# Degrees of the gathered groups by one matmul with a column of ones as the stationary operand

## The chip, the cores and the metric

The kernel runs on one core of a Trainium2 chip. The metric is device microseconds of one execution, from launch to end; the median of several runs counts.

## What is computed

One layer of a graph network on 6250 nodes of 256 features and 200000 edges (`src`, `dst`, sorted by `dst`). The part that matters here is the mean over the neighbours: each node receives the sum of the sparse rows (the 32 largest of 256 features) of the nodes its edges come from, divided by its number of edges, its degree.

```python
h_self, h_neigh = feat @ W_self, feat @ W_neigh
h_sparse = _maxk(h_neigh, 32)
summed = segment_sum(h_sparse[src], dst, num_segments=n)
deg = segment_sum(ones(E), dst, num_segments=n)
gnn = h_self + summed / maximum(deg, 1.0)[:, None]
x = x + gnn + mix(xn)          # linear attention with a gate
x = x + ffn(layernorm(x))      # on the half of the rows with the largest weights
```

## The kernel before

Nodes are handled in 50 tiles of 125. A first stage (to about 260 us) normalises x, computes the neighbour features, keeps the 32 largest of each row and stores the rows as two f16 halves of 256 (a value and what it lacks, times 4096). A short second stage prepares the attention. The third, to about 1600 us, is the one of the change: 50 **positions**, one per tile, written out one after the other. A search for the median weight and a feed-forward over the chosen rows follow.

In a position a tile's `total` (125 x 512, in bank 0 or 4 in turn) is summed in PSUM. There are two ways:

- 41 tiles are **gathered**. Edges come in chunks of 128 and groups of four chunks. POOL gathers each chunk's 128 source rows into a ring of 8 groups by an indirect DMA (L719), as soon as TensorE has freed the slot. VectorE (DVE) builds the group's one-hots, 128 x 4 x 125, in one operation (`visit`, L1445; up to 8 groups ahead). TensorE multiplies, for each chunk, one-hot by rows (125 x 512, L1057) and then the same one-hot by two columns of ones (L1058), which gives the degrees as a column of PSUM bank 7. A position has 5 to 15 groups.
- 9 tiles are **dense** (positions 8, 13, 18, 23, 28, 32, 37, 42, 46). Their edges are so many that they are counted first: `count` makes one-hots of the low part of the source and of a key (DVE, L1461 and L1462, 125 and 500 columns), TensorE multiplies them (L1044), and ACT brings the counts to SBUF (`counts16`). This is done in the gathered positions ahead, up to 48 chunks in each. In the dense position TensorE multiplies 50 blocks of counts by a table of all rows (L1104) and by ones (L1105).

The order on each engine is written out by hand, and semaphores join them. TensorE in position n: front (the gate's hidden layer L1013, projection L1030 and L1033, attention L1019, gate L1025), opening of `total` and of the degree sum with zeros (L1095, L1096), gathered or dense matmuls, closing (L1108, L1109), then the position's counts. It starts the front once DVE has made the `mix` of the position (L1436). DVE: one-hots of position n, then `row_chain` of position n - 1 (L1489 to L1517: neighbour mean, base, layer norm, router weight), the counts of position n, `base_x` and `base_p` (L1545, L1548), the gate's product (L1432), `mix` (L1436); then it waits for `total` and evacuates it:

```python
dve.wait_ge(s_agg, one)
dve.tensor_scalar(col["deg"][:], deg_sum[:, 0:1], 1.0, None, ALU.max).then_inc(s_deg, 1)
c = st.mark(dve.tensor_copy(junk, total[:, 0:C]))
dve.wait_ge(s_deg, one)
b = st.mark(dve.reciprocal(col["rdeg"][:], col["deg"][:]))
st.after(c)
dve.scalar_tensor_tensor(out=agg_sum, in0=total[:, C:2 * C], scalar=1.0 / LO_SCALE,
                         in1=junk, op0=ALU.mult, op1=ALU.add).then_inc(s_aggfree, 1)
```

These are L1553, L1554, L1556 and L1558. TensorE waits for `s_deg` and `s_aggfree` before it opens the sums of the next position. `row_chain` begins with the product of `agg_sum` and the reciprocal degree (L1489).

Of the kernel before, what the change touches and what calls it, by code (L numbers as in the profile page):

```python
# [59 lines left out]
def build(nc, x_d, src_d, dst_d, w_self_d, w_neigh_d, wqkv_d, wproj_d, bproj_d, ln_g_d, ln_b_d, wg1_d, bg1_d,  # L60
# [104 lines left out]
    with ExitStack() as ctx:  # L165
        def sb(name, shape, dt=F32):
            return ctx.enter_context(nc.sbuf_tensor(name, shape, dt))

        def sem(name):
            return ctx.enter_context(nc.semaphore(name))  # L170
# [8 lines left out]
        class Region:  # L179
# [184 lines left out]
        mv = sb("mv", [T, 2])  # L364
        col = {n: sb("col_" + n, [T, 1]) for n in (
            "rstd", "deg", "rdeg", "w", "cnt", "pos", "sgn", "goal", "bit", "thr", "need")}
        best = sb("best", [T, 1], I32)
        accept = sb("accept", [T, 1], I32)

# [53 lines left out]
        s_out = sem("s_out")  # L423
        s_rowout = [sem("s_rowout0"), sem("s_rowout1")]

        s_lag = sem("s_lag")
        s_hot, s_hot_free, s_counts, s_evac = (sem(n) for n in ("s_hot", "s_hot_free", "s_counts", "s_evac"))
        s_table, s_staged, s_tables = sem("s_table"), sem("s_staged"), sem("s_tables")

# [8 lines left out]
        ROUNDS_D = 10  # L438
        CANDS = 2 ** DIGIT - 1
        STEPS_A = (BODY // 2) * 2 * 2 * (TOPK // 8) + 2  # L440
        STEPS_B = 3
        STEPS_C = 7 * 3
        STEPS_D = 6

# [13 lines left out]
        def positions(position):  # L458

            for n in range(NT):  # L460
                position(Place(n))
# [34 lines left out]
        def count_bank(k):  # L496
            return bank[(1, 6)[k % 2]][0:T, 0:KEYS]

        deg_sum = bank[7][0:T, 0:2]
        hg_sum = bank[2][0:GH, 0:T]  # L500
        oT_sum = bank[2][:, T:T + KC * T].rearrange("p (k t) -> p k t", k=KC)
        gateT_sum = bank[3][:, 0:KC * T].rearrange("p (k t) -> p k t", k=KC)
# [398 lines left out]
        def _(pe):  # L901
# [145 lines left out]
            def visit(t, g, release, total):  # L1047

                slot = pe.snap((g % RING) * SLOT_RING)
                visited = pe.snap(g + t)  # L1050
                pe.wait_ge(s_landed, g + 1)
                hot = pe.snap((visited % HOT) * SLOT_HOT)
                pe.wait_ge(s_oh, visited)
                for s in range(GC):
                    onehot_s = part(hot_bytes, HOT, SLOT_HOT, hot, s * T * 2, T * 2).bitcast(F16)
                    row_s = part(ring_bytes, RING, SLOT_RING, slot, s * 2 * C * 2, 2 * C * 2).bitcast(F16)
                    m = pe.matmul(total, onehot_s, row_s, start=False, stop=False, skip_group_check=True)  # L1057
                    d = pe.matmul(deg_sum, onehot_s, ones16[:], start=False, stop=False, skip_group_check=True)  # L1058
                d.then_inc(s_oh_free, 1)
                if release:  # L1060
                    m.then_inc(s_slot_free, 1)
# [7 lines left out]
            mix_open(0, 0)  # L1069
            pe.wait_ge(s_mix, 1)  # L1070
            mix_hidden(1, 0, 1)
            ends = Ends(pe)
            def position(at_):
                n = at_.n
                total = agg_bank(at_)

                def gathered(g0, g1, finals):
                    with pe.If(g1 > g0):
                        with pe.Fori(g0, g1) as g:
                            visit(finals, g, True, total)  # L1080
                    visit(finals, g1, False, total)

                if n:
                    pe.wait_ge(s_pfree, n)
                mine = None if at_.dense else ends.enter(at_)
                ends.look_ahead(at_)
                pe.wait_ge(s_hgpre, n + 2)
                pe.wait_ge(s_mix, n + 1)
                mix_hidden(n + 2, (n + 2) // TURNS, (n + 2) % TURNS)
                project(n, n % TURNS, n + 1)  # L1090
                mix_open(n + 1, (n + 1) % TURNS, n + 1, n + 2)
                if n:
                    pe.wait_ge(s_aggfree, n)
                    pe.wait_ge(s_deg, n)
                pe.matmul(total[:, 0:2], zeros16[:, 0:T], zeros16[:, 0:2], start=True, stop=False, skip_group_check=True)  # L1095
                pe.matmul(deg_sum, zeros16[:, 0:T], zeros16[:, 0:2], start=True, stop=False, skip_group_check=True)  # L1096
                if not at_.dense:
                    gathered(*mine)
                else:
                    pe.wait_ge(s_evac, (at_.tile + 1) * NW)  # L1100
                    pe.wait_ge(s_table, 32 * TABLE_PARTS)
                    with pe.If(dense > 0):
                        for b in range(NT):
                            pe.matmul(total, counts16[:, b, :], table[:, b, :], start=False, stop=False, skip_group_check=True)  # L1104
                            pe.matmul(deg_sum, counts16[:, b, :], ones16[0:T, :], start=False, stop=False, skip_group_check=True)  # L1105
                    with pe.If(general > 0):
                        gathered(*ends.enter_general(at_))
                pe.matmul(total[:, 0:2], zeros16[:, 0:T], zeros16[:, 0:2], start=False, stop=True, skip_group_check=True)  # L1108
                pe.matmul(deg_sum, zeros16[:, 0:T], zeros16[:, 0:2], start=False, stop=True,  # L1109
                          skip_group_check=True).then_inc(s_agg, 1)  # L1110
                for unit in at_.units:
                    count(unit)

            positions(position)

            pe.wait_ge(s_cnt, 1)
            pe.matmul(bank[0][0:T, 0:1], ones[0:T, 0:T], col["cnt"][:], start=True, stop=True).then_inc(s_tot, 1)
# [65 lines left out]
        def _(dve):  # L1183
# [296 lines left out]
            def row_chain(at_):  # L1480

                n, u, half, tile = at_.n, at_.n % 2, at_.half, at_.tile
                x3 = rowbuf[:, u, 0:C]
                st = Places(dve, s_step, [n * 3 + v for v in (1, 2, 3)])
                st.n = STEPS_B
                dve.wait_ge(s_aggfree, n + 2)
                st.after(STEPS_B - 1)
                dve.wait_ge(s_pfree, n + 1)
                a = st.mark(dve.scalar_tensor_tensor(out=x2, in0=agg_sum, scalar=col["rdeg"][:, 0:1], in1=base_p,  # L1489
                                                     op0=ALU.mult, op1=ALU.add))  # L1490
                st.after(a)
                a = st.mark(dve.bn_stats(bn6[:], x2))
                st.after(a)
                a = st.mark(dve.bn_aggr(mv[:], bn6[:]))
                st.after(a)
                a = st.mark(dve.tensor_scalar(shifted, mv[:, 1:2], EPS, None, ALU.add))
                st.after(a)
                a = st.mark(dve.tensor_scalar(halved, shifted.bitcast(I32), 1, None, ALU.logical_shift_right))
                st.after(a)
                a = st.mark(dve.tensor_scalar(root.bitcast(I32), halved, -1.0, float(0x5f3759df), ALU.mult, ALU.add))  # L1500
                st.after(a)
                for three in (3.0, 12.0, 768.0):
                    a = st.mark(dve.tensor_scalar(square, root, root, shifted, ALU.mult, ALU.mult))
                    st.after(a)
                    a = st.mark(dve.scalar_tensor_tensor(out=root, in0=square, scalar=three, in1=root, op0=ALU.subtract, op1=ALU.mult))
                    st.after(a)
                a = st.mark(dve.tensor_scalar(col["rstd"][:], root, -1.0 / 8192, None, ALU.mult))
                st.after(a)
                dve.wait_ge(s_rowout[u], (half + 1) * 32)
                a = st.mark(dve.tensor_scalar(x3, x2, mv[:, 0:1], col["rstd"][:, 0:1], ALU.subtract, ALU.mult))  # L1510
                st.after(a)
                a = st.mark(dve.tensor_tensor_reduce(out=junk, in0=x3, in1=wr, scale=1.0, scalar=0.0, op0=ALU.mult,
                                                     op1=ALU.add, accum_out=col["w"][:]))
                b = st.mark(dve.tensor_tensor(rowbuf[:, u, C:2 * C], x2, x3, ALU.add))
                st.after(a)
                st.mark(dve.tensor_scalar(w_all[:, tile:tile + 1], col["w"][:], br[:, 0:1], None, ALU.add))
                a = st.mark(dve.tensor_scalar(rowbuf[:, u, 2 * C:2 * C + 1], col["w"][:], br[:, 0:1], None, ALU.add))  # L1517
                st.after(a)
                dve.sem_inc(s_res, 1)
                assert st.n == STEPS_C, st.n  # L1520

            def position(at_):
# [17 lines left out]
                for unit in at_.units:  # L1540
# [9 lines left out]
                mix(two)  # L1550
                ends.look_ahead(at_)
                dve.wait_ge(s_agg, one)
                dve.tensor_scalar(col["deg"][:], deg_sum[:, 0:1], 1.0, None, ALU.max).then_inc(s_deg, 1)  # L1553
                c = st.mark(dve.tensor_copy(junk, total[:, 0:C]))  # L1554
                dve.wait_ge(s_deg, one)
                b = st.mark(dve.reciprocal(col["rdeg"][:], col["deg"][:]))  # L1556
                st.after(c)
                dve.scalar_tensor_tensor(out=agg_sum, in0=total[:, C:2 * C], scalar=1.0 / LO_SCALE,  # L1558
                                         in1=junk, op0=ALU.mult, op1=ALU.add).then_inc(s_aggfree, 1)
                assert st.n == STEPS_B and b == STEPS_B - 1  # L1560

            positions(position)
            row_chain(Place(NT - 1))
# [152 lines left out]
```

## Time and profile before

| | |
|---|---|
| median of 3 runs | 1860.35 us (1857.66 to 1860.99) |
| the profiled execution | 1855.6 us, span 1853.5 us |
| TensorE (PE) busy | 1454.9 us, 78% |
| weight loads (PEld) | 932.0 us, 50% |
| VectorE (DVE) | 1294.9 us, 70% |
| GpSimd (POOL) | 1168.2 us, 63% |
| ScalarE (ACT) | 292.7 us, 16% |
| mean granted clock of TensorE | 0.864 |

The profile is of one execution. A share of busy time is an average over stages with different limits. Matmuls overlap, so the time of one (409 ns for 512 columns) is longer than the time from one to the next, and a stretch divided by its matmuls tells the latter. PEclk is the granted clock as a share of 2.4 GHz. A line of a wait names what the engine waited for last. Positions are told apart by the order of their lines in the trace; position 27 ends at 1136 us, position 46 at 1554 us.

### The profile page before, as it was taken

How to read it: one execution, taken by the hardware profiler on the slowest of the kernel's cores; microseconds unless marked ns; L12 is line 12 of the kernel's file. 1: busy time of each engine (PE TensorE's matmuls, PEld its weight loads, DVE VectorE, ACT ScalarE, POOL GpSimd, SP SyncE). 2: the span in 40 equal slices, each digit the busy share in tenths (PEclk: the TensorE clock that was granted, in tenths of full speed). 3: DMA queues.
4: the chain of work that ended last, by engine and by line, in shares of the span. 5: the costliest groups of instructions: out<-in, count | busy, mean ns of one | idle time of the engine just before them, and what ended most of it. 6: DMA issues, size and time to landing. Idle time of an engine off the chain costs nothing.

```text
span 1853.5 us, 29676 instructions
## 1 busy us (share of the span) xinstructions
PE 1454.9 (78%) x6995; PEld 932.0 (50%) x6995; DVE 1294.9 (70%) x4748; ACT 292.7 (16%) x764; POOL 1168.2 (63%) x1260
## 2 busy tenths in 40 slices
PE   2699637676665698798798988989899898339998
PEld 1355336354443454455555655555556556225666
DVE  4999996375776669869679696968869595751111
ACT  1354312000000011111111111111111120002211
POOL 3155557777777777777777777776757674224122
PEclk9799958677776699799899998989899898659999
DMA  9122226355553444344444445343534443314000
GB/s 207 51 81 72 65 66 176 103 141 138 142 142 111 113 128 124 112 130 124 127 129 121 132 121 141 106 138 91 137 106 118 118 115 98 77 37 110 17 23 25
DMA packets 128612, 199.87 MB, mean 108 GB/s; under 512 B 37596, under 2 KB 89643, under 8 KB 128510
## 3 DMA queue, kind: packets, MB, share of 16 engines
q0 software_dynamic: 53616, 131.54, 25.9%
q10 hardware_dynamic: 45176, 47.09, 9.0%
q1 hardware_dynamic: 29718, 20.03, 4.7%
q8 instruction: 45, 0.74, 0.2%
q14 instruction: 57, 0.47, 0.1%
HBM read 162.33 MB, written 35.71 MB: 107 GB/s over the span
## 4 chain that ended last, share of the span: by engine, by line
PE 34%; DVE 25%; POOL 18%; issue 14%; DVEq 3%; DMA 3%; SPq 1%; POOLq 0%; ACT 0%
POOL ring L719 18%; PE bank L1104 7%; DVE region_k L1462 6%; DVE region_k L1461 6%; PE bank L1151 5%; PE bank L1165 4%; PE bank L1057 3%; PE bank L1044 3%; DMA ring<-rows_d,stage 2%; PE bank L958 2%; PE bank L1030 2%; DVEq L1445 1%; DVE region_r L1346 1%; PE bank L1033 1%; PE bank L992 1%
## 5 line engine op out<-in xcount | busy, mean ns | idle before, releaser
L719 POOL DMA_INDIRECT ring<-rows_d,stage x928 | 981.3, 1057 | 347.4 <-issue 271.0
L1057 PE MATMUL bank<-ring,region_v 128*125 x1084 | 355.3, 451 | 139.6 <-SPq L588 138.8
L1461 DVE TENSOR_SCALAR region_k<-iota,region_k 128x125 f16<-128x125 f16 x978 | 302.5, 309 | 123.1 <-PE bank L1044 113.8
L1044 PE MATMUL bank<-region_k 128*125 128x500 f16 x978 | 351.9, 437 | 34.0 <-DVE region_k L1462 16.0
L1462 DVE TENSOR_SCALAR region_k<-iota,region_k 128x500 f16<-128x500 f16 x978 | 359.9, 368 | 0.0
L1057 PEld LDWEIGHTS bank<-ring,region_v 128*125 x1084 | 162.4, 150 | 250.8 <-issue 183.1
L1044 PEld LDWEIGHTS bank<-region_k 128*125 128x125 f16 x978 | 141.5, 147 | 234.4 <-DVE region_k L1462 167.2
L1445 DVE SCALAR_TENSOR_TENSOR region_v<-iota,tile_start,dstT 128x500 f16 x271 | 198.2, 739 | 38.1 <-issue 22.9
L1058 PE MATMUL bank<-ones,region_v 128*125 128x2 f16 x1084 | 188.7, 174 | 0.0
L874 ACT ACTIVATE region_k<-bank 125x500 f16<-125x500 f32 (+1 forms) x117 | 67.7, 579 | 672.1 <-PE bank L1044 669.9
L1058 PEld LDWEIGHTS bank<-ones,region_v 128*125 x1084 | 166.0, 153 | 0.0
L1104 PE MATMUL bank<-region_r,region_k 125*125 125x512 f16 x450 | 124.6, 409 | 0.0
L743 POOL DMA_INDIRECT out_dram<-region_r,region_v x24 | 28.5, 1189 | 125.5 <-DVE region_r L1690 121.8
L691 POOL CAST region_r<-region_r 125x256 f16<-125x256 f32 x50 | 25.0, 500 | 116.7 <-DVE region_r L1350 115.1
L958 PE MATMUL bank<-region_r 128*125 128x512 f32 x200 | 96.4, 605 | 0.0
L1151 PE MATMUL bank<-region_k,region_v 128*128 128x500 f32 (+1 forms) x224 | 86.8, 546 | 1.4 <-DVE region_k L1670 1.4
L1165 PE MATMUL bank<-region_v,region_k 128*125 128x256 f32 x400 | 87.3, 379 | 0.0
L1013 PE MATMUL bank<-region_v,wg1g 128*64 128x125 f32 x208 | 39.3, 321 | 55.6 <-DVE region_v L1436 36.8
L1165 PEld LDWEIGHTS bank<-region_v,region_k 128*125 128x125 f32 x400 | 74.7, 188 | 10.8
L1104 PEld LDWEIGHTS bank<-region_r,region_k 125*125 125x125 f16 x450 | 61.8, 137 | 34.8
L1030 PE MATMUL bank<-region_v 128*125 128x256 f32 x200 | 76.1, 517 | 0.0
L1105 PE MATMUL bank<-ones,region_k 125*125 125x2 f16 x450 | 75.2, 167 | 0.0
(307 smaller groups left out, 1939.0 us busy)
## 6 DMA issues: line engine op xcount, KB each, us to landing
ring<-rows_d,stage POOLq DMA_INDIRECT x928
kept_d<-region_v ACTq DMA_DIRECT2D x50, 252.0 KB
region_v<-xT_d ACTq DMA_DIRECT2D x53, 125.0 KB
xT_d<-region_r ACTq DMA_DIRECT2D x51, 125.0 KB, 2.0
rows_d<-region_r SPq DMA_DIRECT2D x50, 125.0 KB
region_k<-in_x_dram ACTq DMA_DIRECT2D x50, 125.0 KB
out_dram<-region_v ACTq DMA_DIRECT2D x50, 125.0 KB
region_v<-in_x_dram SPq DMA_DIRECT2D x5, 1120.0 KB
```

The source lines that it names most:

```text
L719: pool.indirect_dma_start(out=ring[:, c, :], out_offset=None, in_=rows_d, in_offset=bass.IndirectOffsetOnAxis(ap=stage[:, c:c + 1], axis=0 ...
L958: m = pe.matmul(bank[1 + s % 2][0:T, :], xT[:, s % 2, k * T:(k + 1) * T], wkv[:, k, :], start=(k == 0), stop=(k == KC - 1))
L1030: pe.matmul(p_sum, xTc[:, turn, k * T:(k + 1) * T], w_self[:, k, :], start=(k == 0), stop=False)
L1044: m = pe.matmul(out, lo, key, start=(c == WINDOW_AT[unit.window]), stop=(c + 1 == WINDOW_AT[unit.window + 1]))
L1057: m = pe.matmul(total, onehot_s, row_s, start=False, stop=False, skip_group_check=True)
L1058: d = pe.matmul(deg_sum, onehot_s, ones16[:], start=False, stop=False, skip_group_check=True)
L1104: pe.matmul(total, counts16[:, b, :], table[:, b, :], start=False, stop=False, skip_group_check=True)
L1151: m = pe.matmul(up_bank(n)[:, 0:wide], w1[:, k, n * 128:(n + 1) * 128], x3T[:, g % 2, k, 0:wide], start=(k == 0), stop=(k == KC - 1))
L1165: m = pe.matmul(y_pair(h)[:, u % 2, :], hid[:, g % 2, n, u * T:(u + 1) * T], w2[:, n, :], start=(n == 0), stop=(n == NH - 1))
L1445: dve.scalar_tensor_tensor(out=part(hot_bytes, HOT, SLOT_HOT, hot, 0, SLOT_HOT).bitcast(F16).rearrange("p (a t) -> p a t", a=GC), in0=iota ...
L1461: dve.tensor_scalar(lo, iota[:, 0:T], lo_staged[:, at, u:u + 1], None, ALU.is_equal)
L1462: dve.tensor_scalar(key, iota[:, 0:KEYS], key_staged[:, at, u:u + 1], None, ALU.is_equal).then_inc(s_hot, 1)
```

## The change

The degrees of a group are summed by one matmul in place of four: the column of ones is the stationary operand and the group's four one-hots, 500 columns side by side, are the moving one. The result is a row of 500 on one partition of bank 7, four partial degrees for each of 125 nodes. In dense positions four blocks of counts go together in the same way (13 matmuls for 50 blocks). DVE folds the row to 125 values (`tensor_reduce`) in place of the maximum; `s_deg` tells of the fold. TensorE turns the row into a column by a matmul with a single contraction row, after the front of the next position (`turn_degrees`, also once after the last position), into a spare column of bank 5. The maximum and the reciprocal move to the start of `row_chain`, behind a wait for the turn (`s_degc`).

```diff
-        deg_sum = bank[7][0:T, 0:2]
+        deg_row = bank[7][0:1, 0:GC * T]
+        deg_col = bank[5][0:T, C:C + 1]
...
                     m = pe.matmul(total, onehot_s, row_s, start=False, stop=False, skip_group_check=True)
-                    d = pe.matmul(deg_sum, onehot_s, ones16[:], start=False, stop=False, skip_group_check=True)
+                d = pe.matmul(deg_row, ones16[:, 0:1], part(hot_bytes, HOT, SLOT_HOT, hot, 0, SLOT_HOT).bitcast(F16),
+                              start=False, stop=False, skip_group_check=True)
                 d.then_inc(s_oh_free, 1)
...
+            def turn_degrees(n):
+                pe.wait_ge(s_deg, n)
+                pe.matmul(deg_col, row_deg[0:1, 0:T], ones[0:1, 0:1], start=True, stop=True).then_inc(s_degc, 1)
+
...
                 if n:
                     pe.wait_ge(s_aggfree, n)
-                    pe.wait_ge(s_deg, n)
+                    turn_degrees(n)
                 pe.matmul(total[:, 0:2], zeros16[:, 0:T], zeros16[:, 0:2], start=True, stop=False, skip_group_check=True)
-                pe.matmul(deg_sum, zeros16[:, 0:T], zeros16[:, 0:2], start=True, stop=False, skip_group_check=True)
+                pe.matmul(deg_row[:, 0:2], zeros16[:, 0:1], zeros16[:, 0:2], start=True, stop=False, skip_group_check=True)
...
                             pe.matmul(total, counts16[:, b, :], table[:, b, :], start=False, stop=False, skip_group_check=True)
-                            pe.matmul(deg_sum, counts16[:, b, :], ones16[0:T, :], start=False, stop=False, skip_group_check=True)
+                            if b % GC == GC - 1 or b == NT - 1:
+                                first = b // GC * GC
+                                pe.matmul(deg_row[:, 0:(b + 1 - first) * T].rearrange("p (a t) -> p a t", t=T), ones16[0:T, 0:1],
+                                          counts16[:, first:b + 1, :], start=False, stop=False, skip_group_check=True)
...
             positions(position)
+            turn_degrees(NT)
...
                 dve.wait_ge(s_aggfree, n + 2)
-                st.after(STEPS_B - 1)
+                dve.wait_ge(s_degc, n + 1)
+                a = st.mark(dve.tensor_scalar(col["deg"][:], deg_col, 1.0, None, ALU.max))
+                st.after(a)
+                a = st.mark(dve.reciprocal(col["rdeg"][:], col["deg"][:]))
+                st.after(a)
                 dve.wait_ge(s_pfree, n + 1)
...
                 dve.wait_ge(s_agg, one)
-                dve.tensor_scalar(col["deg"][:], deg_sum[:, 0:1], 1.0, None, ALU.max).then_inc(s_deg, 1)
+                dve.tensor_reduce(row_deg[:], deg_row.rearrange("p (a t) -> p t a", t=T), AX_X, ALU.add).then_inc(s_deg, 1)
                 c = st.mark(dve.tensor_copy(junk, total[:, 0:C]))
-                dve.wait_ge(s_deg, one)
-                b = st.mark(dve.reciprocal(col["rdeg"][:], col["deg"][:]))
                 st.after(c)
```

The remaining lines declare the new tile `row_deg` and the semaphore, close the degree sum in its new shape, and count one mark less in `STEPS_B` (the mark of L1516 goes with it).

## Rows read from the trace of the kernel before

**Rows 1.** POOL's gathers (L719) by stretches: from:to us, length, busy (count), PEclk, DMA share, GB/s.
```profile
305.00:1136.00 831.00, 645.47 (x609) 0.85 0.46 126
...
1194.00:1560.00 366.00, 239.83 (x228) 0.91 0.41 114
1560.00:1594.00 34.00, 24.73 (x24) 0.89 0.50 132
```

**Rows 2.** Waits: POOL from 1194 to 1594 us, TensorE from 1120 to 1140 (total us, times, longest).
```profile
POOL ring L719 <- PE bank L1057: 65.3, 18, 20.0
...
PE bank L1057 <- SPq L588: 3.4, 1, 3.4
```

**Rows 3.** Stretches: length, busy of PE, PEld, DVE, ACT, POOL (counts), clock, DMA; then L1489 alone.
```profile
1158.10:1229.50 71.40, 64.17 (x296) 36.53 (x296) 67.05 (x250) 13.34 (x39) 53.26 (x50) 0.93 0.39 113
1229.50:1253.30 23.80, 20.56 (x129) 15.54 (x130) 7.09 (x29) 2.55 (x11) 13.37 (x14) 0.86 0.52 142
...
1158.10:1229.50 71.40, 1.43 (x3) 0.93 0.39 113
```

**Rows 4.** Timeline of DVE, position 30 into 31: start us, length us, engine, line.
```profile
1206.81 0.15 DVE L1553 TENSOR_SCALAR col_deg<-bank 125x1 f32<-125x1 f32 x1
1206.88 0.42 DVE L1554 COPY region_v<-bank 125x256 f32<-125x256 f32 x1
1207.21 0.15 DVE L1556 RECIPROCAL col_rdeg<-col_deg 125x1 f32<-125x1 f32 x1
1207.33 0.43 DVE L1558 SCALAR_TENSOR_TENSOR region_k<-bank,region_v 125x256 f32<-125x256 f32 x1
1208.07 0.74 DVE L1445 SCALAR_TENSOR_TENSOR region_v<-iota,tile_start,dstT 128x500 f16 x1 [0.31 <-issue]
...
1213.88 0.15 DVE L1496 TENSOR_SCALAR region_v<-mv 125x1 f32<-125x1 f32 x1
1214.07 0.15 DVE L1498 TENSOR_SCALAR region_v<-region_v 125x1 int32<-125x1 int32 x1
```

**Rows 5.** Waits of DVE from 1158 to 1554 us.
```profile
DVE col_deg L1553 <- PE bank L1109: 46.0, 4, 13.1
```

**Rows 6.** Stretches of one line: L1104 in position 37, L1044 in position 2 (PE, PEld).
```profile
1345.54:1359.24 13.70, 13.70 (x50) 6.84 (x50) 1.00 0.55 157
...
450.01:455.08 5.07, 5.07 (x25) 3.29 (x24) 1.00 0.28 78
```

**Rows 7.** Groups by line, DVE: shapes and count, busy us, mean ns, idle before.
```profile
L1355 DVE TENSOR_TENSOR region_r<-region_r,region_k 125x1280 f32<-125x1280 f32 x10 | 14.9, 1488 | 1.3 <-DVE region_r L1355 1.3
...
L1213 DVE TENSOR_REDUCE small<-region_k 128x1 f32<-128x1664 f32 x1 | 1.9, 1886 | 0.0
...
L1225 DVE TENSOR_REDUCE bcol<-region_r 51x1 f32<-51x392 f32 x1 | 0.6, 553 | 0.0
```

**Rows 8.** Timeline: gate matmuls in position 39, a one-column fp32 matmul with its reader.
```profile
1392.02 0.63 PE L1025 MATMUL bank<-hgT,wg 65*128 65x125 f32 x4
...
1600.44 0.58 PE L1117 MATMUL bank<-col_cnt,ones 125*125 125x1 f32 x2 [6.39 <-DVE region_v L1569]
1601.06 0.16 DVE L1571 TENSOR_SCALAR col_pos<-bank 125x1 f32<-125x1 f32 x1 [0.67 <-PE bank L1117]
```

**Rows 9.** Timeline, position 39: the opening on TensorE and the row chain's start on DVE.
```profile
1392.48 0.17 PE L1095 MATMUL bank<-zeros 128*125 128x2 f16 x1
...
1391.28 0.48 DVE L1489 SCALAR_TENSOR_TENSOR region_v<-region_k,col_rdeg 125x256 f32<-125x256 f32 x1
```

**Rows 10.** Stretches, TensorE alone: the fronts of positions 37 and 38 (PEclk behind the count).
```profile
1339.40:1345.45 6.05, 6.05 (x24) 0.60 0.73 209
1359.43:1363.17 3.74, 3.74 (x27) 1.00 0.00 0
```

**Rows 11.** Timeline of DVE: two steps of a count in position 31.
```profile
1218.48 0.26 DVE L1461 TENSOR_SCALAR region_k<-iota,region_k 128x125 f16<-128x125 f16 x1
...
1218.90 0.50 DVE L1461 TENSOR_SCALAR region_k<-iota,region_k 128x125 f16<-128x125 f16 x1
```

More of the change, by code:

```diff
@@ L366, in build @@
             "rstd", "deg", "rdeg", "w", "cnt", "pos", "sgn", "goal", "bit", "thr", "need")}
+        row_deg = sb("row_deg", [1, T])
         best = sb("best", [T, 1], I32)
@@ L424, in build @@
         s_rowout = [sem("s_rowout0"), sem("s_rowout1")]
-        s_lag = sem("s_lag")
+        s_lag, s_degc = sem("s_lag"), sem("s_degc")
         s_hot, s_hot_free, s_counts, s_evac = (sem(n) for n in ("s_hot", "s_hot_free", "s_counts", "s_evac"))
@@ L440, in build @@
         STEPS_A = (BODY // 2) * 2 * 2 * (TOPK // 8) + 2
-        STEPS_B = 3
+        STEPS_B = 2
         STEPS_C = 7 * 3
@@ L1108, in position @@
                 pe.matmul(total[:, 0:2], zeros16[:, 0:T], zeros16[:, 0:2], start=False, stop=True, skip_group_check=True)
-                pe.matmul(deg_sum, zeros16[:, 0:T], zeros16[:, 0:2], start=False, stop=True,
+                pe.matmul(deg_row[:, 0:2], zeros16[:, 0:1], zeros16[:, 0:2], start=False, stop=True,
                           skip_group_check=True).then_inc(s_agg, 1)
@@ L1515, in row_chain @@
                 st.after(a)
-                st.mark(dve.tensor_scalar(w_all[:, tile:tile + 1], col["w"][:], br[:, 0:1], None, ALU.add))
+                dve.tensor_scalar(w_all[:, tile:tile + 1], col["w"][:], br[:, 0:1], None, ALU.add)
                 a = st.mark(dve.tensor_scalar(rowbuf[:, u, 2 * C:2 * C + 1], col["w"][:], br[:, 0:1], None, ALU.add))
@@ L1559, in position @@
                                          in1=junk, op0=ALU.mult, op1=ALU.add).then_inc(s_aggfree, 1)
-                assert st.n == STEPS_B and b == STEPS_B - 1
+                assert st.n == STEPS_B
             positions(position)
```

## The prediction

> **What bounds the kernel now.** I read the gather line of POOL by stretches first, then the waits of POOL and TensorE, then DVE by stretches, and last the instructions of one position.
>
> The stage of the positions runs from about 305 to 1595 us. POOL issues 928 gathers in it, and up to 1136 us it does nothing else: 609 in 831 us, 1.36 us each; from 1194 to 1560 us it needs 1.61 us each, and the last 24 again 1.42 us [rows 1]. What slowed it in between is in the waits: after 1194 us POOL stood 65.3 us because no ring slot was free, while TensorE last waited for a landed group in position 27, 3.4 us [rows 2], and then not before 1565 us. So the gathers set the pace up to position 27, positions 28 to 46 are set by something else, and the last three (47 to 49) wait for gathers that were held back.
>
> That something is VectorE. From the end of dense position 28 to the end of position 31 it is busy for 67.05 of 71.40 us; in the dense position behind it only for 7.09 of 23.80 [rows 3]. The pattern repeats three times with 4, 4 and 3 row chains, 14 in all (the row shows the first three), each time followed by a dense position. In the 14 positions the degree maximum follows the mix on DVE directly, so the aggregate was long ready; DVE has one unbroken chain from there: evacuation, one-hots, row chain, counts, base, gate, mix. A microsecond added to DVE there moves the end by one. In the four dense positions of this part DVE waits 46.0 us for TensorE, at most 13.1 [rows 5].
>
> **The change, part by part.**
>
> *TensorE, dense.* A pair (512 columns, then 2 columns) takes 13.70 us / 50 = 0.274 us at full clock; 25 count matmuls of 500 columns, each with its own 125-column weights, take 5.07 us, so 0.21 each and 0.216 for 512 columns [rows 6]. The small matmul thus costs 0.058. New: 50 x 0.216 + 12 x 0.21 + 0.11 = 13.43 us, a gain of 0.27 per dense position. The Trainium skill (TensorE: Matmul & The Clock Gate, Back-to-back issue gap) puts a matmul of up to 64 columns at a floor of about 25 ns, which speaks against the change: the fifty would then be worth only 1.25 us against 2.6 added, and the total below would be some 8 us higher. The rows show 0.274 for the pair, not 0.241, so I keep the row.
>
> *TensorE, gathered.* Per group 4 x 0.274 = 1.10 before, 4 x 0.216 + 0.21 = 1.07 after: nothing, and DVE or the gathers cover it in all gathered positions.
>
> *TensorE, turn.* One fp32 matmul with a single contraction row; four such passes of the gate take 0.63 with the tail of the last [rows 8], so 0.2 us. Its wait for the folded row costs nothing: DVE folds at the start of its chain and TensorE reaches the turn after a front of at least 3.74 us [rows 10]. In the five dense positions 28 to 46 this sums to 5 x (0.2 - 0.27) = -0.3 us.
>
> *DVE, evacuation.* Before: maximum at 1206.81, copy 0.07 later, last step at 1207.33, 0.45 after the copy [rows 4]. The reciprocal lies inside the copy's latency, so taking it out of there gains nothing; the maximum gains 0.07. The fold of 500 values on one partition is not in the trace. Folds of 392 and 1664 values take 0.553 and 1.886 us [rows 7], that is 0.14 plus 1.05 ns per value, so 0.67; the issue of the next overlaps the last 0.08. Net: 0.59 - 0.07 = 0.52 us. Ends: 0.553 (the 392 fold) below, and 1.49 above, a DVE operation on 1280 values [rows 7], should 125 short strided sums cost more than one long one. I take 0.67, as the one-hot build, also 125 x 4, takes 0.74.
>
> *DVE, row chain.* Maximum and reciprocal now stand ahead of it, each waiting for the one before; dependent one-column steps follow each other at 0.19 us [rows 4]: 0.38 us. So 0.90 us per position, and 14 x 0.90 = 12.6.
>
> *The new wait.* The row chain now waits for the turn, and behind it on DVE stand the chain, the position's counts, base, gate and mix, for which TensorE's next front waits. In position 39 TensorE opens the total at 1392.48, but DVE began the row chain at 1391.28 [rows 9]. The turn goes just before the opening; its result reaches DVE after about 0.42 us (the four passes of 0.63 less two), or 0.62 as the one-column matmul at 1600.44 shows [rows 8]. DVE comes 0.52 later than before, so the wait there is 1.20 + 0.42 - 0.52 = 1.1. By the same subtraction five others of the 14 wait (34, 36, 40, 44, 45; opening 0.5 to 0.7 behind): 3.5 us together, between 2.2 and 4.7 with a latency of 0.2 or 0.62. The other eight find the result ready.
>
> In dense positions the wait is long, some 9 us, as there are no one-hots ahead of the row chain. DVE's 13.1 us of idle time covers it; base, gate and mix then end some 6 us before the dense matmuls. Without that cover each would cost up to 9 us.
>
> *Up to position 27.* 0.9 us in each of positions 24 to 26, 2.7, stays under the 3.4 us that TensorE waits in 27 [rows 2]; before that the landings cover it. In 47 to 49 the held-back gathers do.
>
> *After position 49* nothing covers: 0.9. No DMA and no POOL or SP step is added, dropped or moved.
>
> Sum: 12.6 + 3.5 + 0.9 - 0.3 = 16.7 us. The profiled execution took 1855.6 us (span 1853.5), the median of the runs is 1860.35, 0.26% more. So 1872.3 against the profile, and **1877.0** against the median.
>
> **Rivals.**
>
> *Dear fold.* At 1.49 us the fold adds 0.82 x 15 = 12.3: 1889. For it: nothing in the trace is strided and short like this. Against: the time of the two folds is linear in the values.
>
> *No change.* If the gathers set the pace to the end, only the last chain counts, 0.9 us: 1861. Against: the 65.3 us of POOL's waits. It holds if DVE's added time is under what POOL leaves it, and after position 27 POOL leaves nothing.
>
> *The clock.* A front of TensorE (first gate matmul to opening) that follows waiting for counts took 6.05 us at 0.60 of the clock, a mixture of 1.2 and 2.4 GHz; one that follows 50 dense matmuls 3.74 us at 1.00 [rows 10]. The Trainium skill (same page, What's actually happening) says that the slow state is the default and activity lifts it; the rows agree. If the 500-column matmuls kept the engine at 2.4 GHz, the four slow dense fronts would give back some 9 us and the turn would come in time (3.5): 1864. Against: in the counts ahead of these fronts nothing changes. The opposite, all ten fronts behind counted positions slow, adds some 4 us: 1881.
>
> *Faster: fewer collisions.* A count step of DVE takes 0.26 us alone and 0.50 where a gather is issued [rows 11], so 0.24 per collision; 197 gathers (50 in the stretch shown) fall into the four DVE-bound stretches. If the longer chain shifted them into the dense positions, each would give 0.24 back; with 85 of them the 16.7 are outweighed by another 3.7, 1857. Against: gathers follow the slots that visits free, just ahead of the counts, and that order stays.
>
> **How the numbers follow.** A measurement tells about 0.2%, 3.7 us, from no change. Forecast 0.62, between 1874 (fold of 0.553: 1.8 less; waits of 2.2: 1.3 less) and 1882 (waits of 4.7, slow fronts); dear fold 0.14; clock 0.11, half of it within 0.2% and half above; no change 0.06; faster 0.07, which also holds what I don't see. Faster 0.07, same 0.11, slower 0.82. The range, 1864 to 1891, takes in the clock and the dear fold and leaves out no change and faster.
>
> **What would show it.** Right: the fold at 0.6 to 0.75 us 50 times; row chains 1.0 to 1.4 us after the last one-hot has started; position times between 29 and 46 longer by 0.9 us, by 1.3 to 2 where DVE waits for the turn; 13.4 us for dense matmuls; more of POOL's waits for slots than 65.3 us, by some 13. Wrong: DVE's time in the 14 positions unchanged, fewer of POOL's waits, a fold over 1 us, fronts at full clock, or lateness that reaches position 27.

## The result, and the profile after

The changed kernel took **1911.31 us** (median of 8 runs, 1909.31 to 1914.46) against 1859.01 for the kernel before in the same comparison: ratio 1.0282, 95% interval 1.0264 to 1.0299. That is 52 us more; the prediction was 16.7 more, and its range ended at 1891. The sign was right, the size was three times too small. The profiled execution took 1915.84 us.

The page of the kernel after, its head and the group of the fold (columns: line, engine, operation, shapes and count, busy us, mean ns, idle time before and what ended it):

```profile
span 1913.7 us, 27955 instructions
...
PE 1546.8 (81%) x5949; PEld 845.1 (44%) x5949; DVE 1334.3 (70%) x4798; ACT 293.6 (15%) x764; POOL 1155.5 (60%) x1260
...
L1568 DVE TENSOR_REDUCE row_deg<-bank 1x125 f32<-1x500 f32 x50 | 33.3, 665 | 91.2 <-PE bank L1119 90.5
```

TensorE has fewer instructions than before and is busier. The fold, a size that no row of before showed, is 0.665 us long. Most of the idle time in front of it is DVE waiting for the closing matmul (L1119): that is the dense positions. POOL's waits after 1194 us (engine, line, what it waited for: us in all, times, longest) are the row that answers to [rows 2]:

```profile
POOL ring L721 <- PE bank L1059: 100.3, 8, 25.9
```

65.3 had become 100.3: the gathers are further from being the bound. Whatever costs 52 us is on the side of TensorE and VectorE.

The first clue is one dense position, number 37. From the start of its opening (1382.77) to the start of its last closing matmul (1399.67) it takes 16.90 us; in a window of that length, the total matmuls alone (from:to, length, busy of PE and of PEld with counts, clock, DMA share, GB/s):

```profile
1382.85:1399.75 16.90, 13.57 (x50) 5.77 (x50) 1.00 0.34 95
```

16.90 us at full clock. Before it was 13.70 for the fifty pairs alone [rows 6] and 13.86 from the opening to the last closing matmul, whose lines are:

```profile
1345.45 0.17 PE L1095 MATMUL bank<-zeros 128*125 128x2 f16 x1
...
1359.31 0.20 PE L1109 MATMUL bank<-zeros 128*125 128x2 f16 x1
```

The prediction said 13.43 for the matmuls. And in the kernel after TensorE's weight loads stand still in front of each degree matmul and behind it (timeline of PEld in that position: start us, length us, line, operation, idle before):

```profile
1384.02 0.08 PEld L1114 LDWEIGHTS bank<-region_k,ones 125*1 125x1 f16 x1 [0.39 <-issue]
1384.33 0.62 PEld L1111 LDWEIGHTS bank<-region_r,region_k 125*125 125x125 f16 x4 [0.22 <-issue]
1385.33 0.08 PEld L1114 LDWEIGHTS bank<-region_k,ones 125*1 125x1 f16 x1 [0.38 <-issue]
1385.64 0.62 PEld L1111 LDWEIGHTS bank<-region_r,region_k 125*125 125x125 f16 x4 [0.23 <-issue]
```

The 512-column matmuls among themselves follow each other at 0.216 us, but the one-column load starts 0.308 us after the start of the matmul in front of it (1383.714 to 1384.022 in the trace), and the next 125-column load 0.302 after the start of the degree matmul. I read this as a load that waits until the matmul in front has left the array. Before, every stationary operand in this stream had 125 columns, and a load started within 0.03 us of the start of the matmul in front: loads ran ahead of the matmuls.

To see where the rest came from, I set the instants at which VectorE evacuates each position against those of the profile before, and split the sum by kind of position. One execution against one: the two profiled ones differ by 60 us where the medians differ by 52, so some 8 us are chance, and the table doesn't show where; 3.4 us of the 60 lie behind position 49 and outside it.

| added, us | after | 125 columns | fold and moved steps alone |
|---|---|---|---|
| up to position 28 | 27.6 | 13.1 | 8.2 |
| 14 gathered positions, 29 to 45 | 15.6 | 11.9 | 12.8 |
| dense 32, 37, 42, 46 | 13.9 | -2.2 | 0.0 |
| 47 to 49 | -0.3 | -1.6 | -0.4 |

(The two columns on the right are kernels of the next section.) The second line is what I forecast, 12.6 and 3.5, in part by luck (see below). The first and the third were to be nothing.

### The profile page after: what moved, and what is told of

It is laid out like the page before. It is cut to its first block, busy times and chain, and to the rows that moved or that the text cites. A ratio compares the mean times of both kernels' runs of the same rounds, so it can differ in the third digit from the quotient of the medians.

```text
span 1913.7 us, 27955 instructions
## 1 busy us (share of the span) xinstructions
PE 1546.8 (81%) x5949; PEld 845.1 (44%) x5949; DVE 1334.3 (70%) x4798; ACT 293.6 (15%) x764; POOL 1155.5 (60%) x1260
## 4 chain that ended last, share of the span: by engine, by line
PE 35%; DVE 33%; issue 13%; POOL 11%; DVEq 4%; DMA 3%; SPq 1%; POOLq 0%; ACTq 0%; ACT 0%
POOL ring L721 10%; DVE region_k L1472 8%; DVE region_k L1473 8%; PE bank L1111 6%; PE bank L1162 5%; PE bank L1176 4%; PE bank L1059 3%; PE bank L1032 2%; PE bank L1114 2%; PE bank L960 2%; DVEq L1456 2%; PE bank L1035 2%; PE bank L1021 2%; DMA ring<-rows_d,stage 2%; DVE region_r L1357 1%
## 5 line engine op out<-in xcount | busy, mean ns | idle before, releaser
L721 POOL DMA_INDIRECT ring<-rows_d,stage x928 | 968.4, 1044 | 420.7 <-issue 274.2
L1059 PE MATMUL bank<-ring,region_v 128*125 x1084 | 315.6, 417 | 103.1 <-SPq L590 102.8
L1046 PE MATMUL bank<-region_k 128*125 128x500 f16 x978 | 346.0, 418 | 28.0 <-DVE region_k L1473 6.7
L1046 PEld LDWEIGHTS bank<-region_k 128*125 128x125 f16 x978 | 133.6, 139 | 230.0 <-DVE region_k L1473 176.7
L1059 PEld LDWEIGHTS bank<-ring,region_v 128*125 x1084 | 134.4, 142 | 208.9 <-issue 170.4
L1060 PE MATMUL bank<-region_v,ones 128*1 x271 | 106.9, 395 | 0.0
L1568 DVE TENSOR_REDUCE row_deg<-bank 1x125 f32<-1x500 f32 x50 | 33.3, 665 | 91.2 <-PE bank L1119 90.5
L1683 DVE COPY region_k<-bank 128x500 f32<-128x500 f32 (+1 forms) x14 | 8.1, 618 | 93.7 <-PE bank L1152 93.7
L1060 PEld LDWEIGHTS bank<-region_v,ones 128*1 128x1 f16 x271 | 21.5, 79 | 115.4 <-issue 115.4
```

The source lines that it names most:

```text
L721: pool.indirect_dma_start(out=ring[:, c, :], out_offset=None, in_=rows_d, in_offset=bass.IndirectOffsetOnAxis(ap=stage[:, c:c + 1], axis=0 ...
L1046: m = pe.matmul(out, lo, key, start=(c == WINDOW_AT[unit.window]), stop=(c + 1 == WINDOW_AT[unit.window + 1]))
L1060: d = pe.matmul(deg_row, ones16[:, 0:1], part(hot_bytes, HOT, SLOT_HOT, hot, 0, SLOT_HOT).bitcast(F16), start=False, stop=False, skip_grou ...
```

## The experiments

**The stationary operand.** Theory 1 was that the array is set up anew when the size of the stationary operand changes; its rivals were VectorE's longer chain and the small stationary operand as such. The kernel "wide" gives the degree matmuls, opening and closing 125 columns of ones (or zeros); the result then stands in 125 equal rows, of which row 0 is folded. Nothing else changes.

```diff
-        ones16 = sb("ones16", [128, 2], F16)
+        ones16 = sb("ones16", [128, T], F16)
+        DEG_COLS = T
+        deg_rows = bank[7][0:DEG_COLS, 0:GC * T]
...
-                d = pe.matmul(deg_row, ones16[:, 0:1], part(hot_bytes, HOT, SLOT_HOT, hot, 0, SLOT_HOT).bitcast(F16),
+                d = pe.matmul(deg_rows, ones16[:, 0:DEG_COLS], part(hot_bytes, HOT, SLOT_HOT, hot, 0, SLOT_HOT).bitcast(F16),
```

> The degree matmuls, their opening and their closing use a stationary operand of 125 columns in place of 1; the fold and the turn stay. Theory 1 (a change between a stationary operand of 125 columns and one of 1 makes TensorE load the weights only when the matmul before is through, some 0.09 us each way): dense matmuls 13.4 us in place of 16.9, a gathered group 1.08 us in place of 1.31, time 1872 to 1880, which leaves the 16 us that VectorE's fold, its two moved steps and the turn were forecast to cost. Theory 2 (the 500-column matmul itself or VectorE's chain and its wait for the turn carry the 52 us): dense 16.9 us again, time 1905 to 1912.

Measured: 1878.35 us, ratio 1.0106 (1.0083 to 1.0129), as theory 1 had it. Two kernels with only that one number changed, to 64 and to 66:

> Stationary operand of 64 columns for the degrees. Theory 1, as a change of the array's column tile (64 columns fill half of it, 125 the whole): still stalled, dense near 16.9 us, time 1905 to 1912. Theory 1b (what stalls is the short load itself, or any difference in the number of columns): a load of 64 columns and one of 66 act alike. Theory 2: 1905 to 1912.

> Stationary operand of 66 columns for the degrees, two more than in the run before. Theory 1 as a change of the column tile: no stall, dense 13.4 us, time 1872 to 1880, some 32 us under the run with 64. Theory 1b: the same as with 64 columns, whichever that is. Theory 2: 1905 to 1912.

Measured: 64 columns 1912.83 us, 1.0291 (1.0261 to 1.032); 66 columns 1881.1 us, 1.0103 (1.0076 to 1.013): each 1 us above the range of theory 1 as a change of the column tile, and far apart, which speaks against theories 1b and 2. The same position 37 in the three, total matmuls alone; wide, then 66 columns, then 64:

```profile
1362.56:1376.22 13.66, 12.94 (x50) 6.77 (x50) 1.00 0.39 109
```

```profile
1364.37:1378.01 13.64, 12.94 (x50) 6.78 (x50) 1.00 0.43 117
```

```profile
1381.87:1399.16 17.29, 13.58 (x50) 5.77 (x50) 1.00 0.36 101
```

And PEld's timeline with 66 columns, where loads follow each other without idle time, and with 64, where they don't:

```profile
1366.19 0.11 PEld L1116 LDWEIGHTS bank<-region_k,ones 125*66 125x66 f16 x1
1366.41 0.78 PEld L1113 LDWEIGHTS bank<-region_r,region_k 125*125 125x125 f16 x4
1367.27 0.11 PEld L1116 LDWEIGHTS bank<-region_k,ones 125*66 125x66 f16 x1
```

```profile
1383.11 0.11 PEld L1116 LDWEIGHTS bank<-region_k,ones 125*64 125x64 f16 x1 [0.39 <-issue]
1383.44 0.62 PEld L1113 LDWEIGHTS bank<-region_r,region_k 125*125 125x125 f16 x4 [0.22 <-issue]
1384.44 0.11 PEld L1116 LDWEIGHTS bank<-region_k,ones 125*64 125x64 f16 x1 [0.39 <-issue]
```

Two columns decide about 35 us of the whole (1.0291 less 1.0103, of 1860), with the same instructions, the same fold and the same turn. So it isn't the amount of work. The runs give the price: from one degree load to the next 1.31 us with one column (1384.02 to 1385.33) and 1.08 with 66 (1366.19 to 1367.27), so 0.23 us for each degree matmul that stands between matmuls of 125 columns. Thirteen of them are 3.0 of the 3.24 us between 16.90 and 13.66; the opening and the closing, which change size too, hold the rest. The Trainium skill (TensorEngine Tiling (Array Packing), Key Properties) says that changing the tiling mode drains TensorE; the same page of the Trainium skill lists column tiles of 128, 64 and 32 (Available Configurations). A boundary between 64 and 66 columns agrees with it, but the trace doesn't name a mode: shown are the boundary and the price, and that it is the column tile that changes is argued from them.

**Where it costs.** One column in the gathered positions only ("wide_dense"), or in the dense ones only ("wide_gathered"):

> 125 columns in the dense positions, the openings and the closings, 1 column in the gathered groups. Theory 1: dense 13.4 us and a gathered group 1.31 us; nine dense positions give back 3.4 us each where TensorE sets the pace, so 1880 to 1890. Theory 2: 1905 to 1912.

> The other half of the run wide_dense: 125 columns in the gathered groups, openings and closings, 1 column in the dense positions only. If the stalls cost only where TensorE ends the position, the dense ones: dense 16.9 us, a gathered group 1.08 us, time 1902 to 1911. If the stalls in the gathered groups carry a good part of the 33 us between the changed kernel and the run wide: 1885 to 1898.

Measured: 1.0105 (1.0082 to 1.0128), the same as wide; and 1.0247 (1.0222 to 1.0271). So the stall costs time in the dense positions, where TensorE sets the end, all nine of them (from the first to the last of the 50 total matmuls it is 16.00 us in each of the nine in the kernel after, 13.16 in wide): 9 x 3.24 = 29 us of the 33 that lie between after and wide (1.0282 less 1.0106). In gathered positions it comes 271 times as well, and alone it costs nothing that these runs can tell; beside the dense ones it adds 1.0282 less 1.0247, some 6 us, with an uncertainty nearly as large. The traces show where it could: the 14 gathered positions grew by 15.6 us in both kernels with one column there (after, wide_dense) and by 11.9 in both with 125 (wide, wide_gathered), one execution each.

**The turn.** The rest, some 20 us in wide, was to be VectorE's steps or the wait for the turn, which in the dense positions keeps DVE up to 9.0 us. "wide_early" puts the turn ahead of the last part of the front:

```diff
+                if n:
+                    turn_degrees(n)
                 mix_open(n + 1, (n + 1) % TURNS, n + 1, n + 2)
                 if n:
                     pe.wait_ge(s_aggfree, n)
-                    turn_degrees(n)
```

> The run wide with the turn ahead of the gate's matmuls and the attention's, so that the degrees reach VectorE some 1 to 2 us earlier. If VectorE's wait for the turn (some 68 us in the trace of wide, nearly all in dense positions) is covered there by its idle time: 1873 to 1881, as wide. If that wait carries the 18 us that wide is over the kernel before: under 1868.

Measured: 1883.41 us, 1.0137 (1.0116 to 1.0159): no gain, and a loss against wide's 1.0106 that is as large as its uncertainty. DVE's waits for the turn in the nine dense positions did become shorter, 50.9 us in all instead of 66.5. So that wait isn't what costs.

**VectorE's additions alone**, in the kernel before: an unused fold of 500 sums at the evacuation ("fold_only"); two dependent one-column steps at the head of the row chain, the reciprocal among them ("moved_only"); both ("fold_moved").

```diff
+                dve.tensor_reduce(row_deg[:], total[0:1, 0:GC * T].rearrange("p (a t) -> p t a", t=T), AX_X, ALU.add)
                 c = st.mark(dve.tensor_copy(junk, total[:, 0:C]))
```

```diff
-                st.after(STEPS_B - 1)
+                dve.wait_ge(s_deg, n + 1)
+                a = st.mark(dve.tensor_scalar(col["deg2"][:], col["deg"][:], 1.0, None, ALU.max))
+                st.after(a)
+                a = st.mark(dve.reciprocal(col["rdeg"][:], col["deg2"][:]))
+                st.after(a)
```

> The kernel before with one more operation on VectorE in each position, a fold of 500 sums on one partition (its result is not used): 0.59 us more ahead of the copy. If VectorE's time counts only in positions 29 to 45 and at the end, as forecast: 15 x 0.59 = 9 us, ratio 1.005. If VectorE is the bound already from about position 18 on, where its own waits show none outside the dense positions: 23 x 0.59 = 14 us, ratio 1.007. If it is not the bound: under 1.002.

> The kernel before with only the moved steps: the maximum stays at the evacuation, the reciprocal goes to the head of the row chain behind one more one-column step, so two dependent steps stand there as in the kernel after. What is open: of the 18 to 20 us that remain with 125-column stationary operands, the fold is worth 7.6. Theory 1 (the rest is mostly VectorE's own chain): two steps at 0.19 us, 0.38 x 15 = 5.7 us, ratio 1.003. Rival (the rest is the turn on TensorE and its wait): the two steps are covered, ratio 1.000 to 1.001.

> The kernel before with both of VectorE's additions, the unused fold and the moved steps, and nothing of TensorE's: the matmuls of the degrees stay as they were, there is no turn. Theory 1 (VectorE's steps add up, TensorE's part is the remaining 5 us or so): 7.6 + 5.7 = 13.3 us, ratio 1.0072. Rival 1 (the turn is the larger part): 8 to 9 us, ratio 1.0045 or less. Rival 2 (the steps lengthen each other by pushing positions behind the gathers or TensorE's bounds loads): 18 us, ratio 1.0097, as with the 125-column stationary operands.

Measured: 1.0041 (1.0027 to 1.0055), 1.004 (1.0021 to 1.0059), and both 1.0087 (1.0058 to 1.0116): 7.6, 7.5 and 16 us. The totals add up within their intervals, which put the turn as the larger part (rival 1) out; between theory 1's 13.3 and rival 2's 18 us they don't decide. Stage by stage the additions don't add: from position 22 to 28 the growth is 8.6, 8.2 and 9.7 us, in the 14 gathered positions behind it 6.4, 2.8 and 12.8 (one execution each). Against wide's 1.0106 some 3 us are left for the turn and its wait, which the intervals don't tell from nothing.

16 is more than the 12.8 of the table's second line. In fold_moved, positions 23 to 28 alone grew by 9.7 us (130.46 to 140.18), little more than with either addition alone. TensorE's timeline ahead of dense position 23 there, and the clock of its front in 23 and in 28:

```profile
1023.78 1.60 PE L1045 MATMUL bank<-region_k 128*125 128x500 f16 x4
1029.38 1.07 PE L1014 MATMUL bank<-region_v,wg1g 128*64 128x125 f32 x4 [4.00 <-issue]
```

```profile
1029.38:1035.89 6.51, 6.51 (x24) 0.55 0.78 208
1146.08:1152.28 6.20, 6.20 (x24) 0.58 0.72 202
```

The same two fronts in the kernel before:

```profile
1029.36:1033.07 3.71, 3.71 (x25) 1.00 0.44 105
1140.30:1144.04 3.74, 3.74 (x26) 1.00 0.43 115
```

Between the last count and the front TensorE reads three bounds registers (in the trace 0.30, 0.30 and 1.82 us long, with steps between). In the kernel before TensorE was late in these two positions, with counts still queued, and the reads ran beside them (0.30 us each). With VectorE the later one, the queue is empty, the 4.00 us are idle, and the front behind them runs at 0.55 of the clock. Each addition alone does the same in both positions. To test that, the reads go behind the front in dense positions, in the kernel before ("late_look") and with VectorE's additions ("steps_late"):

```diff
-                ends.look_ahead(at_)
+                if not at_.dense:
+                    ends.look_ahead(at_)
...
                 mix_open(n + 1, (n + 1) % TURNS, n + 1, n + 2)
+                if at_.dense:
+                    ends.look_ahead(at_)
```

> The kernel before with one thing moved: in a dense position TensorE reads the bounds of the position after behind its front instead of ahead of it. In the kernel before the front of dense positions 32, 37, 42 and 46 starts some 4 us after the last count, 16.4 us in all, with the cause given as issue; TensorE reads three registers there. Theory 1 (these loads are exposed, as TensorE has nothing queued): the 4 us vanish in the four positions and, if the idle time is also what drops the clock of these fronts (6.05 us at 0.60 against 3.74 at 1.00), another 2.3 each: 16 to 25 us, ratio 0.9865 to 0.991. Rival (VectorE or the gathers take the time back): ratio over 0.997.

> The kernel with both of VectorE's additions (unused fold, moved steps), and the bounds read behind the front in dense positions. What is open: in the kernel with both additions the stretch from the evacuation of position 22 to that of position 28 grew from 130.46 to 140.18 us, more than six times the 0.9 us of the steps. Theory 1 (VectorE, made the later one, leaves TensorE with nothing queued at dense positions 23 and 28, and its loads of 4 us and a slow front come into the open): the stretch is 136 us or less here, and the total is 12.6 to 14 us above the kernel with late loads alone. Rival (the steps themselves, through the gathers or the counts): 139 us or more.

Measured: late_look 1851.48 us, 0.997 (0.9954 to 0.9986); steps_late 1863.03 us, 1.0024 (1.0006 to 1.0042). In steps_late the stretch from 22 to 28 took 133.7 us, not 140, as theory 1 had it: that speaks for the reads as the cause there. It is one execution, and late_look's took 138.8 with no addition; but that one, 1862.92 us, was the slowest of seven and 11 us over their median. The distance of steps_late to late_look is 0.0054, 10 us with an uncertainty of some 5, against 16 for the same steps with exposed reads, also with 5: lower, but not clear of noise.

And late_look fell short of both its cases, 5.6 us instead of 16 to 25. In its profiled execution dense positions 32, 37, 42 and 46 gained 9.9 us, but up to position 28 it lost 12.8. Of the idle time, part only moved behind the front (TensorE's waits, late_look):

```profile
PE bank L1098 <- issue: 15.5, 9, 2.8
```

In all nine dense positions of that execution the dense matmuls wait for the reads, 1.7 us on average, also in the five where the reads had been hidden (in steps_late 5.9 us in four positions). Behind such a wait the dense matmuls themselves can be slow. In position 23 the front has 3.90 us of matmuls at full clock, then come 2.73 us of waiting, and the dense matmuls run at 0.81 (18 likewise, 8 and 37 at 0.89; the other five take 13.7 us at 1.00):

```profile
1042.85:1059.58 16.73, 16.73 (x100) 0.81 0.56 163
```

The front of position 28 stays slow, 5.84 us at 0.71.

**A shorter VectorE chain.** If VectorE's chain sets the pace, taking an operation from it must gain. "copy_act" is the kernel before with the copy of the high half on ScalarE; "copy_late" adds the late reads.

```diff
-                c = st.mark(dve.tensor_copy(junk, total[:, 0:C]))
+                dve.wait_ge(s_high, one)
...
+            def keep_high(at):
+                act.wait_ge(s_aggfree, at.n + 1)
+                act.wait_ge(s_agg, at.n + 1)
+                act.activation(ybias[:, 0, 0, :], agg_bank(at)[:, 0:C], ACT.Copy).then_inc(s_high, 1)
```

> The kernel before with the copy of the high half of the sums (0.45 us on VectorE's chain in each position) done by ScalarE as soon as the sums are closed; VectorE waits for it and does the last step first, then the reciprocal. If VectorE's chain sets the pace late: 0.38 us less in 15 to 23 positions, 1850 to 1855, faster than both. If TensorE or the gathers set it: 1857 to 1861.

> The kernel before with the copy of the high half on ScalarE (ratio 0.9953 by itself) and the bounds read late. If the one shortens VectorE's chain in the sparse positions and the other TensorE's in the dense ones, the gains add: 0.9953 less 0.009 to 0.0135, so 0.982 to 0.986. Rival (they overlap, as a VectorE that is earlier at a dense position waits there): no better than the late loads alone.

Measured: copy_act 1850.0 us, 0.9953 (0.9935 to 0.9972), as expected of a VectorE chain that sets the pace; copy_late **1844.95 us, 0.9922 (0.9894 to 0.995)**, which is the product of the two (0.9953 x 0.997). That is as if the gains added: the interval leaves out the late reads alone, but it hardly leaves out copy_act alone. The expected figure was missed since late_look's had been. Both are faster than the kernel before, by 0.5 and 0.8%, and than the kernel after.

## Why the prediction was wrong, and where it was right

**TensorE, dense: the failed step that cost most.** "A gain of 0.27 per dense position" took the price of a 500-column matmul from the counts [rows 6]. Those have stationary operands of 125 columns throughout; the change's has one column and stands alone between four of 125. Measured: 16.90 us instead of 13.43. The step "nothing" for the gathered groups failed in the same way, but there the cover held, save for a few us. With 125 columns the position takes 13.66, 0.20 less than before, so the row was good for the shape that it showed. The rule that I weighed against the change, the floor of the Trainium skill (TensorE: Matmul & The Clock Gate, Back-to-back issue gap) for small matmuls, would have made it a loss of 1.35; wide shows a gain, so here the row was right. (The line of the Trainium skill that gives the 25 ns also has 62 ns, for instructions that are not decoded in hardware. The 58 of the rows is near that; no run tells which of the two holds here.) The rule that did bear on the change, the one on tiling modes, I hadn't weighed. In the last four dense positions the step is worth 13.9 us in the table: 4 x 3.04 for the matmuls and 4 x 0.40 for the turn.

**Up to position 27: the second failed step.** "Before that the landings cover it" read TensorE's wait for a landed group as slack. It is slack of TensorE. The added work is on VectorE, which in the kernel before waits some 73 of the 497 us between 640 and 1136 for TensorE and transfers, in few places. Its two largest waits there, the first in dense positions, the second in three others:

```profile
DVE col_deg L1553 <- PE bank L1109: 30.5, 4, 7.8
DVE region_k L1461 <- PE bank L1044: 23.9, 3, 12.4
```

For VectorE's work alone the step held up to position 22: there fold_moved, with some 0.9 us more in each position, 20 us in all, stands 1.5 us ahead of the kernel before (one execution each, and chance is a few us). It is in the next six positions that the step fails. In the kernel after POOL, too, waits for free slots long before position 28, so there the gathers no longer set the pace throughout (from 640 us to position 27; after, then before):

```profile
POOL ring L721 <- PE bank L1059: 30.2, 13, 8.8
```

```profile
POOL ring L719 <- PE bank L1057: 4.9, 16, 0.3
```

And five of the nine dense positions lie up to 28, of which my sum took only 28 in: 5 x 3.04 is 15 of the 27.6 us. Of the rest, fold_moved shows 8.2, the larger part of it the bounds reads of TensorE that come into the open at 23 and 28. A read of over 1 us ahead of a front is in the trace of before four times after 300 us, of fold_moved six times, of after seven. The seventh lies ahead of position 13:

```profile
787.02 1.07 PE L1015 MATMUL bank<-region_v,wg1g 128*64 128x125 f32 x4 [4.00 <-issue]
```

There the kernel after loses 6.9 us, where 8 and 18 lose 2.2 and 3.4; wide, which has this read too, loses 4.5, fold_moved nothing. That is the size of the remaining 4 us. What brought it into the open at 13 wasn't tested.

**VectorE's terms were right.** The fold was put at 0.67 and took 0.665, so the dear fold is excluded. Position 30 into 31 of the kernel after (timeline of DVE) answers to [rows 4]:

```profile
1236.25 0.66 DVE L1568 TENSOR_REDUCE row_deg<-bank 1x125 f32<-1x500 f32 x1
1236.84 0.40 DVE L1569 COPY region_v<-bank 125x256 f32<-125x256 f32 x1
1237.27 0.42 DVE L1571 SCALAR_TENSOR_TENSOR region_k<-bank,region_v 125x256 f32<-125x256 f32 x1
1238.01 4.70 DVE L1456 SCALAR_TENSOR_TENSOR region_v<-iota,tile_start,dstT 128x500 f16 x6 [0.31 <-issue]
1242.63 0.15 DVE L1499 TENSOR_SCALAR col_deg<-bank 125x1 f32<-125x1 f32 x1
1242.81 0.16 DVE L1501 RECIPROCAL col_rdeg<-col_deg 125x1 f32<-125x1 f32 x1
1243.01 0.48 DVE L1504 SCALAR_TENSOR_TENSOR region_v<-region_k,col_rdeg 125x256 f32<-125x256 f32 x1
```

From the start of the evacuation to the first one-hot it is 1.76 us instead of 1.26, so 0.50 where 0.52 was put, and two steps of 0.19 stand ahead of the row chain, the 0.38. For these steps alone fold_moved has 12.8 in the 14 positions, the sum had 12.6.

That the table's 15.6 also meets the sum with the waits, 16.1, is luck. Without the stall in the gathered groups the 14 positions grew by 11.9 in wide and in wide_gathered, which have the turn too; DVE waited 1.4 and 3.1 us for it there, 4.8 in the kernel after, and beside fold_moved's 12.8 nothing of these waits shows. What the sum booked as waits came in through the stall, which it didn't have (one execution each).

**The wait for the turn** came in 39, 40, 41, 44 and 45, not in 34 and 36: 1.17, 0.68, 0.53, 1.99 and 0.38 us, 4.8 together against 3.5. Position 39 was worked out at 1.1; in wide it doesn't wait. Its timeline in the kernel after, TensorE's rows and then VectorE's, the row chain first:

```profile
1432.89 0.61 PE L1027 MATMUL bank<-hgT,wg 65*128 65x125 f32 x4
1433.43 0.37 PE L1077 MATMUL bank<-ones,row_deg 1*125 1x1 f32 x2
1433.73 0.22 PE L1102 MATMUL bank<-zeros 128*125 128x2 f16 x1
```

```profile
1433.91 0.16 DVE L1499 TENSOR_SCALAR col_deg<-bank 125x1 f32<-125x1 f32 x1 [1.17 <-PE bank L1077]
```

The turn itself was mis-sized: from the start of the gate matmuls to the opening 0.84 us instead of 0.46 [rows 8, 9], so 0.4 where I took 0.2; it consists of two passes. In the dense positions the wait of up to 9.0 us was covered, as forecast.

**The other rivals.** No change and fewer collisions are out by the total. The clock went the other way for the fronts: nothing lifted the slow ones, and two that had been at 1.00 fell to 0.55 and 0.58 in fold_moved (over the whole execution the mean granted clock of the kernel after rose all the same, from 0.864 to 0.893). The prediction put the slow dense fronts down to waiting for counts; what lies ahead of them in the trace of before is the register reads, with 4.0 to 4.3 us of idle TensorE each. Ahead of position 32:

```profile
1232.74 1.06 PE L1013 MATMUL bank<-region_v,wg1g 128*64 128x125 f32 x4 [4.03 <-issue]
```

**Put together:** 29 us from the stall in the dense positions and 16 from VectorE's steps, with the reads that they expose, leave some 7 of the 52 for the stall in the gathered groups and the turn, which these runs don't tell apart.

## What to carry to other kernels

A matmul's price is that of its shape among its neighbours: before taking it from a row, check that the row has the same number of stationary columns as the matmuls around it, and keep a stream on one side of such a boundary (here 66 columns among 125 were enough), even if most of the result is thrown away. A wait covers added work only on the engine that has it; for work added to VectorE, look at VectorE's own waits, stretch by stretch, and then at what the other engines did while VectorE was not the last.

## What was not expected of the hardware

Between 64 and 66 stationary columns lies a step of 3.65 us in one dense position (17.29 against 13.64), at the same clock and with the same 63 matmuls; with one column it is 16.90. The load itself is cheaper when it is small (0.08 us with one column, 0.11 with 64 or 66, 0.14 with 125), and nothing was gained by it.

Three register reads ahead of the front of position 23 left TensorE idle for 0.55 us while counts were queued (before) and for 4.00 us when none was (fold_moved), and the front behind them took 6.51 us instead of 3.71.
